# Preparation of a conditioned transformer stack: the orthogonal factor applied in two parts, new step orders, no warm-up matmuls

### Which function is being tuned?

```python
# layer 0: mode_to_rank is 64 x 64, input_basis 64 x 256, output_basis 64 x 256
gram = raw.T @ raw
chol = cholesky(gram + 0.0001 * eye, lower=True)
inv_chol = solve_triangular(chol, eye, lower=True)
q = raw @ inv_chol.T
signs = sign(sum(q * raw, axis=0)); signs[signs == 0] = 1
mtr = q * signs
proj = einsum('bsd,kd->bsk', x, input_basis) * cond_256[:, None, :]
hidden = einsum('bsk,kr->bsr', proj, mtr) * cond_64[:, None, :]
x = x + einsum('bsr,ro->bso', hidden, output_basis)
x = x + L1(x, cond_256)   # conditioned RMS norm, attention, conditioned RMS norm, SwiGLU of 1024
x = x + L2(x, cond_256)   # attention times a coherence gate, plus a field softmax(LN(mlp(cond)) @ pe.T)
x = x + L3(x, mask, cond_256)  # masked attention, RMS norm, scale and shift by the condition
```

### Which lines change?

The factor is no longer put together. Each half is applied without its root: the inverse pivots are used for the Schur complement (`y_over`), the signs come from the pivots, and root, sign and cond_64 become one gain per output row. x and the A half of the product are summed in PSUM ahead of the end of C (`onto_x1`), and the C half is added last; layer 1 reads x1 from PSUM for its squares. The sign test is pivot >= 1e-4 instead of the sum of q times raw. The splits of w_gate and w_hid stand behind the scalings of the A half. The basis tiles have 64 columns or 32 rows instead of a padded 128, and three memsets go. All `busy` calls are gone, and the step lists of tensor, vector, scalar and gpsimd have a new order.

```diff
-SMALL_CLEARS, CLEARS = 11, 23
+SMALL_CLEARS, CLEARS = 8, 20
 ORDER = {
     "tensor": """
-        1.0:ortho 1.0:rank 1.0:cond 1.0:turn 1.1:mix 1.0:xT 1.1:cond 1.0:q 1.0:k 1.1:xT 1.0:v 1.1:q 1.1:k 1.0:smax:0-13 1.1:v
+        1.0:xT 1.1:xT 1.0:q 1.0:k 1.1:q 1.1:k 1.1:v 1.0:smax:0-9 1.0:v 1.0:smax:10-15 1.0:probs:0-3 1.1:smax:0-1 1.0:probs:4-5
...
     "vector": """
-        1.0:top 1.0:ortho 1.0:shares 1.0:cond 1.0:xn 1.1:cond 1.0:xT 1.1:xn 1.0:q 1.0:k 1.1:xT 1.1:q 1.1:k 1.0:smax:0-8 1.0:neg:0
+        1.0:top 1.0:cond 1.1:cond 1.0:xn 1.1:xn 1.0:xT 1.1:xT 1.0:q 1.0:k 1.0:shares 1.1:q 1.1:k 1.0:smax:0-8 1.0:neg:0
...
     "scalar": """
-        1.0:top 1.0:rank 1.0:squares 1.0:turn 1.1:mix 1.0:xT 1.1:squares 1.0:q 1.0:k 1.1:xT 1.1:q 1.1:k 1.0:v 1.1:v 2.0:split
+        1.0:top 1.0:squares 1.1:squares 1.0:xT 1.1:xT 1.0:q 1.0:k 1.1:v 1.1:q 1.1:k 1.0:v 1.0:probs:0-15 1.1:probs:0-7 1.0:wo
...
# VectorE, behind eliminate("A")
+            turn_inverse("A", inv_a_t)
+            pivots_out("A")
+            link(dve.reciprocal(inv_pivots[:], pivots["A"][:]))
+            dve.wait_ge(s_low_out, low_out["y"])
+            mark["y_over"] = note(dve.tensor_scalar(y_over[:], y[:], inv_pivots[:], None, ALU.mult))
...
+            sign("A")
+            dve.wait_ge(s_low, low["schur"])
+            link(dve.scalar_tensor_tensor(gj["C"][:, 0:HC], banks[3][0:HC, 0:HC], -1.0, start_c[:], ALU.mult, ALU.add))
             eliminate("C")
-            inverse(inv_c, inv_c_t)
-            mark["inv_c"] = count[0]
+            turn_inverse("C", inv_c_t)
+            pivots_out("C")
+            sign("C")
+            dve.wait_ge(s_low, low["from_c1"])
+            dve.wait_ge(s_gain, 2)
+            dve.tensor_scalar(from_c[:, 1, :], banks[5][0:HC, 0:S], gain["C"][:, 1:2], None, ALU.mult).then_inc(s_from_c1, 1)
...
                     if what == "cond":
-                        bank = head.wait_filled(dve, n, b, "cond")
-                        dve.wait_ge(*x_loaded.at(b, 16))
-                        dve.tensor_tensor(xres[:, b, :, :], bank[:, :].rearrange("p (t d) -> p t d", t=TC), of.x_in[:], ALU.add)\
-                            .then_inc(x1_ok.of(b), 1)
+                        dve.wait_ge(s_x1, b + 1)
+                        for t in reversed(range(TC)):
+                            if t == 0:
+                                dve.wait_ge(*sq1.at(b, 1))
+                            dve.tensor_copy(xres[:, b, t, :], x1_banks[b][t][:, 0:D]).then_inc(x1_ok.of(b), 1)
# GpSimd
+            def gains(name, k):
+                pool.wait_ge(s_vch, mark[name, "pivots"])
+                pool.tensor_tensor(root[name][:], pivots[name][:], half[0:HC, 0:1], ALU.pow).then_inc(s_root, 1)
+                pool.wait_ge(s_root, k)
+                pool.wait_ge(s_vch, mark[name, "signed"])
+                pool.tensor_tensor(gain[name][:], signed[name][:], root[name][:].to_broadcast([HC, NBATCH]), ALU.mult).then_inc(s_gain, 1)
# ScalarE
+            act.wait_ge(s_low, low["from_a"])
+            act.wait_ge(s_gain, 1)
+            for b in range(NBATCH):
+                act.activation(from_a[:, b, :], banks[4][0:HC, b * S:(b + 1) * S], ACT.Identity, scale=gain["A"][:, b:b + 1]).then_inc(s_low_out, 1)
+            act.wait_ge(s_low, low["u"])
+            act.copy(u[:, :, :], banks[5][0:HC, :].rearrange("p (b s) -> p b s", b=NBATCH)).then_inc(s_low_out, 1)
+            act.wait_ge(s_fs, 1)
+            act.copy(fld[0:NBATCH, 0, :], banks[3][0:NBATCH, S:2 * S]).then_inc(s_scores, 1)
+            for split in SPLITS[1:3]:
+                split_hi(act, *split)
             rest_out(3, len(rests))
+            act.wait_ge(s_low, low["from_c0"])
+            act.wait_ge(s_gain, 2)
+            act.activation(from_c[:, 0, :], banks[4][0:HC, 0:S], ACT.Identity, scale=gain["C"][:, 0:1]).then_inc(s_from_c0, 1)
# TensorE
+            for b in range(NBATCH):
+                pe.wait_ge(*x_loaded.at(b, 16))
+                pe.wait_ge(s_mean, 3)
+                for t in range(TC):
+                    pe.matmul(x1_banks[b][t][:, 0:D], ident[:], own[b].x_in[:, t, :], start=True, stop=False)
+                pe.wait_ge(s_low_out, low_out[f"from_a{b}"])
+                onto_x1(b, from_a, 0, False)
+            pe.wait_ge(s_scores, 1)
             rest(3, len(rests))
             pe.wait_ge(s_lo1, len(rests))
-            def busy(n, bank):
-                for _ in range(n):
-                    pe.matmul(bank[:, :], ident_bf[:], big_k[:, :, :].rearrange("p c s -> p (c s)"), start=True, stop=True)
...
+            pe.wait_ge(s_low_out, low_out["u"])
+            pe.wait_ge(s_vch, mark["C", "inverse"])
+            for b in range(NBATCH):
+                pe.matmul(banks[4 + b][0:HC, 0:S], inv_c_t[:], u[:, b, :], start=True, stop=True).then_inc(s_low, 1)
+            pe.wait_ge(s_from_c0, 1)
+            onto_x1(0, from_c, 1, True).then_inc(s_x1, 1)
+            pe.wait_ge(s_from_c1, 1)
+            onto_x1(1, from_c, 1, True).then_inc(s_x1, 1)
+            pe.wait_ge(*x1_ok.at(1, TC))
+            pe.wait_ge(*sq1.at(1, TC))
```

More of the change, by code:

```diff
@@ L85 @@
 }
-FILL = {
-}
-ONCE = ("turn", "ortho", "top", "shares")
+ONCE = ("top", "shares")
 FI = 0.3 * 0.7
@@ L267, in cond_resid_kernel @@
         pe_t = setup([P, DC, S])
-        w_basis = setup_late([P, DC, P])
-        w_outb = sb("w_outb", [P, D])
+        w_basis = setup_late([P, DC, C])
+        w_outb, rank = sb("w_outb", [HC, 2, D]), sb("rank", [HC, 2, NBATCH])
         w_gate, w_hid = ([sb(f"{name}_{part}", [P, DC, FF], F32R) for part in PARTS] for name in ("w_gate", "w_hid"))
@@ L296, in cond_resid_kernel @@
         cvec = sb("cvec", [P, NV, NBATCH])
-        h_rank = sb("h_rank", [P, S])
         w_mod = sb("w_mod", [CM, 2 * D])
         less_ident = sb("less_ident", [P, P], F32R)
-        gj, gj_row = setup_more([HC, C]), setup_more([HC, C])
+        gj = {"A": setup_more([HC, C]), "C": setup([HC, C])}
+        gj_row = setup_more([HC, C])
         pivot_rows = [setup_more([HC, C]) for _ in range(2)]
[L306 to L311, removed]
+        steps = setup([HC, 3])
+        pivots, twice, root = ({name: setup([HC, 1]) for name in "AC"} for _ in range(3))
+        signed, gain = ({name: setup([HC, NBATCH]) for name in "AC"} for _ in range(2))
+        inv_pivots = setup([HC, 1])
+        cross, y, y_over, m1, inv_a_t, inv_c_t, start_c = (setup([HC, HC]) for _ in range(7))
+        turned = setup([C, 2, HC])
+        from_a, u, from_c = xres[0:HC, :, 1, :], setup([HC, NBATCH, S]), setup([HC, NBATCH, S])
         keys_left = own[0].xn
@@ L322, in cond_resid_kernel @@
         s_vch = sem("s_vch")
-        s_gram, s_cond, s_z, s_turned, s_q = (sem(f"s_{a}") for a in ("gram", "cond", "z", "turned", "q"))
-        s_cvec, s_tanh, s_m1_t, s_first_half, s_turned_t, s_root = (sem(f"s_{a}") for a in ("cvec", "tanh", "m1_t", "first_half", "turned_t", "root"))
-        s_mtr, s_rank, s_tables, s_raw_field, s_var, s_rstd, s_fld, s_fld_t = (sem(f"s_{a}") for a in ("mtr", "rank", "tables", "raw_field", "var", "rstd", "fld", "fld_t"))
+        s_gram, s_cond, s_low, s_low_out, s_x1 = (sem(f"s_{a}") for a in ("gram", "cond", "low", "low_out", "x1"))
+        s_cvec, s_tanh, s_root, s_gain, s_from_c1, s_scores = (sem(f"s_{a}") for a in ("cvec", "tanh", "root", "gain", "from_c1", "scores"))
+        s_tables, s_raw_field, s_var, s_rstd, s_fld, s_fld_t = (sem(f"s_{a}") for a in ("tables", "raw_field", "var", "rstd", "fld", "fld_t"))
+        low = {name: i + 1 for i, name in enumerate(("y", "q_a", "schur", "m1", "t_c", "from_a", "u", "from_c0", "from_c1"))}
+        low_out = {name: i + 1 for i, name in enumerate(("y", "q_a", "m1", "t_c", "from_a0", "from_a1", "u"))}
+        s_from_c0 = sem("s_from_c0")
         s_silu, s_mod_scaled = sem("s_silu"), sem("s_mod_scaled")
@@ L333, in ev @@
             return Event({b: sem(f"{name}_{b}") for b in batches}, per)
[L336 to L339, removed]
+        LATER_ONES = range(1, NBATCH)
+        x_loaded, h_spec_ok, x1_ok = ev("x_loaded", 16), ev("h_spec_ok", 1), ev("x1_ok", TC)
         sq1, ms1, inv1, xn_ok = ev("sq", TC), ev("ms", 1), ev("inv", 1), ev("xn_ok", TC)
@@ L398, in banks_of @@
                     return [(head, what, self.qk_lo, "qk".index(what) + 1)]
[L399 to L405, removed]
+                reader = {"xT": (x_lo[self.n], 1) if self.n > 1 else (self.xt, DC),
                           "v": (v_raw if self.n == 2 else self.vp, 1), "coh1": (c1_ok, DC), "coh2": (ez_ok, 1), "sumv": (share_ok, 1), "yT": (yt_ok, DC)}
@@ L505, in link, with note @@
                 dve.wait_ge(s_vch, count[0])
+            def note(a):
+                count[0] += 1
+                a.then_inc(s_vch, 1)
+                return count[0]
             def eliminate(name):
[L511 to L517, removed]
+                m = gj[name]
+                row_ok = note(dve.stream_shuffle(pivot_rows[0][:], m[:], mask=[0] * 32))
                 bulk_ok = row_ok
```

(69 more changed lines are left out.)

220 lines of the change are left out of this document (87 added, 133 removed).

### What did one profiled run look like?

One profiled execution on the slowest core, in us unless ns is written; L12 is line 12 of the kernel. 1 busy time (PEld: TensorE's weight loads), 2 busy tenths in 40 slices (PEclk: granted clock), 3 DMA queues, 4 the chain that ended last, 5 costly groups with the idle time before them and its releaser, 6 DMA issues.

```text
span 273.6 us, 4729 instructions; the slowest of 8 cores (266.7 to 273.6 us)
## 1 busy us (share of the span) xinstructions
PE 211.6 (77%) x1513; PEld 148.9 (54%) x1513; DVE 191.0 (70%) x885; ACT 117.1 (43%) x257; POOL 62.2 (23%) x87
## 2 busy tenths in 40 slices
PE   0008986947686779879996999999879888879880
PEld 0008342514375654547995997796757555634350
DVE  2999359996346988843737549953993798896074
ACT  1001854421462183765120620178269316575931
POOL 8800100003110000030036000021364314135813
PEclk9999985885789656988998899999999999986998
DMA  3789980000038100000000320028003306000002
GB/s 67 163 108 283 312 295 4 0 4 0 2 118 303 43 1 1 4 4 0 0 2 0 124 109 0 1 78 312 0 2 117 118 2 231 2 5 1 2 0 77
DMA packets 10750, 19.81 MB, mean 72 GB/s; under 512 B 2208, under 2 KB 4324, under 8 KB 10214
## 3 DMA queue, kind: packets, MB, share of 16 engines
q1 hardware_dynamic: 10726, 19.51, 22.7%
HBM read 9.45 MB, written 0.52 MB: 36 GB/s over the span
## 4 chain that ended last, share of the span: by engine, by line
PE 50%; DVE 27%; ACT 7%; issue 6%; POOL 5%; DMA 3%; ACTq 0%; DVEq 0%; POOLq 0%; SPq 0%
PE bank L1445 9%; PE bank L1262 7%; DVE rowmax L669 6%; PE bank L1402 6%; PE bank L1459 4%; PE bank L1385 4%; ACT work L1119 3%; PE bank L1367 3%; DMA cvec<-in_cond_64t 3%; PE bank L1425 3%; PE bank L1269 2%; PE bank L1195 2%; DVE raw L527 2%; DVE raw L535 2%; DVE raw L533 2%
## 5 line engine op out<-in xcount | busy, mean ns | idle before, releaser
L1119 ACT ACTIVATE work<-bank 128x512 f32<-128x512 f32 x84 | 44.1, 616 | 13.0 <-PE bank L1385 12.7
L669 DVE TENSOR_REDUCE rowmax<-bank 128x2 f32<-128x512 f32 x64 | 39.6, 677 | 2.6 <-PE bank L1367 2.4
L1367 PE MATMUL bank<-ks,qs 63*128 63x256 f32 x192 | 23.5, 343 | 9.0 <-DVE rowmax L669 4.5
L1402 PE MATMUL bank<-work,vp 128*32 128x256 f32 x384 | 27.6, 422 | 1.2 <-ACT work L1142 0.9
L1367 PEld LDWEIGHTS bank<-ks,qs 63*128 63x128 f32 x192 | 16.2, 208 | 17.6 <-DVE rowmax L669 6.4
L1385 PE MATMUL bank<-qs,ks 64*128 64x256 f32 x192 | 23.8, 344 | 2.4 <-DVE rowmax L669 0.9
L1385 PEld LDWEIGHTS bank<-qs,ks 64*128 64x128 f32 x192 | 16.2, 212 | 13.7 <-issue 8.6
L666 DVE CUSTOM_DVE_ANT_0 c1t<-bank,big_q 128x256 bf16<-128x256 f32 x64 | 22.9, 420 | 0.0
L688 DVE STREAM_TRANSPOSE raw<-bank 128x512 f32<-128x512 f32 x12 | 8.6, 714 | 17.6 <-PE bank L1402 17.6
L891 POOL TENSOR_TENSOR work<-work,big_k 128x512 f32<-128x512 f32 x12 | 13.6, 1159 | 21.0 <-ACT work L1117 21.0
L1402 PEld LDWEIGHTS bank<-work,vp 128*32 128x32 f32 x384 | 11.4, 118 | 11.1 <-issue 4.6
(11 more groups left out here) (248 smaller groups left out, 482.9 us busy)
## 6 DMA issues: line engine op xcount, KB each, us to landing
qs<-parts SPq DMA_DIRECT2D x18, 256.0 KB, 2.5
ks<-parts SPq DMA_DIRECT2D x18, 256.0 KB, 2.7
staged_in<-in_w_in SPq DMA_DIRECT2D x2, 768.0 KB, 7.1
parts<-in_w_gate SPq DMA_DIRECT2D x1, 1024.0 KB, 13.1
parts<-in_w_hid SPq DMA_DIRECT2D x1, 1024.0 KB, 15.0
w_down<-in_w_down SPq DMA_DIRECT2D x1, 1024.0 KB, 16.6
staged_in<-in_w_in SPq DMA_DIRECT2D x1, 1024.0 KB, 4.8
w_out<-in_w_out SPq DMA_DIRECT2D x3, 256.0 KB, 14.8
```

The costliest lines, as they stand in the source:

```text
L669: a = dve.tensor_reduce(tops.rearrange("p (t a) -> p t a", a=1), bank[:, :].rearrange("p (t s) -> p t s", t=TC), AX, ALU.max)
L1119: act.activation(tile, scores, ACT.Exp, scale=HD ** -0.5).then_inc(L.probs.of(b), 1)
L1367: m = pe.matmul(bank[h][:, t * S:(t + 1) * S], of.qs[at, column, t * P:(t + 1) * P], of.ks[at, column, :], start=True, stop=True)
L1402: m = pe.matmul(pv_bank[HW * i:HW * (i + 1), (k % 2) * S:(k % 2 + 1) * S], of.vp[:, c, DC * (j % HALF) + j // HALF, :], probs_tile(n, b, j ...
```

### How long did it take before?

| | before |
|---|---|
| time, median of 3 runs | 279.73 us (276.19 to 280.31) |
| profiled execution, its time / its span | 275.7 us / 273.6 us |
| TensorE matmul busy | 211.6 us (77%) |
| VectorE busy | 191.0 us (70%) |
| ScalarE busy | 117.1 us (43%) |
| GpSimd busy | 62.2 us (23%) |
| chain that ended last, by engine | PE 50%, DVE 27%, ACT 7%, issue 6%, POOL 5%, DMA 3% |
| spans of the cores | 266.7 to 273.6 us |

### What happened to the run time?

The kernel now needs 3.3% less time.

| | before | after |
|---|---|---|
| time, median of 4 runs on the same chip | 277.96 us (275.46 to 280.31) | 266.51 us (265.69 to 267.77) |
| ratio of the times | | 0.9666 (95% interval 0.9588 to 0.9745) |
| profiled execution, its time / its span | 275.7 us / 273.6 us | 267.77 us / 265.6 us |
| median span of the eight cores | 269.05 us | 259.5 us |
| TensorE / VectorE / ScalarE / GpSimd busy | 211.6 / 191.0 / 117.1 / 62.2 us | 210.7 / 189.5 / 118.7 / 62.0 us |

Two of the four executions of the kernel before (279.73 and 280.31 us) fell into a slower state of the chip, and the ratio leaves them out: it compares 275.46 and 276.19 us with all four of the kernel after. So the kernel is 3.3% faster, about 9 us. No engine does noticeably less work; the work stands closer together.

What follows compares the result with a forecast made beforehand. It took the serial chain of waits ahead of the first attention layer as the bound. Preparation, 2.5 to 3 us, plus new step orders, 1 to 2, gave about -4 to -5 us: 275 us, range 269 to 281.

Steps and rivals of the forecast that it cites:

- The step that failed: Step orders of the layers: 1 to 2 us gained, since the earlier second sequence leaves fewer gaps.
- The preparation: Ahead of the first attention layer: about 2.5 to 3 us gained after the cost of the dropped warm-up.
- 4.8 us were to be removed behind the elimination: From the end of the second Gram block's elimination to conditioned x: 3.3 us instead of 8.1.
- The later start of the second elimination: Second elimination on VectorE: starts about 0.5 us later, as the Schur step has one more hand-over.
- The missing warm-up: First q and k products: run at half rate at first without warm-up products, costing 1.5 to 2 us.
- The way to the other side: Split of w_gate and w_hid, now later, ends near 68 us; kernel takes 283 us; slower by over 2%: chance 0.10.

Runs made afterwards that it cites:

- those up to the border alone: Kernel before with its old preparation, given the new step orders up to the scores of layer 2 and the old orders from there; 268.63 us, ratio 0.9778.

### Why was the prediction wrong?

The forecast was 275 us with a range of 269 to 281; the kernel takes 266.51. The direction was right, the size was not. Two things make up the 8.5 us. The forecast lies 4 to 5 us below 279.73 us, the median known then, while the executions behind the ratio are 275.46 and 276.19; that is some 4 us. And the gain was about 9 us instead of 4 to 5; that is nearly all in one term.

**The main cause.** The larger part of the gain comes from the new step orders alone: put on the old preparation, warm-up included, they took the kernel to 0.9765 of its time (0.9715 to 0.9816), and the stretch from the first row maximum of layer 1 to the last of layer 2 from 116.6 to 110.6 us (medians of the eight cores). Most of that lies at the border of layers 1 and 2. Of these 6.0 us, 3.05 came when only the split of layer 2's weights was moved (ScalarE's copy behind the fifth feed-forward step, GpSimd's subtraction between the two norms; ratio 0.9880), and 2.25 more when the second sequence's transposes and first two feed-forward steps were put ahead of layer 2's first products (ratio 0.9797). The new order of layer 2's own steps is worth another 1.1 us; the parts are from different traces and add up to a little more than the whole. Before, the subtraction, 4.51 us on GpSimd, ran together with two scalings on VectorE, which took 4.81 us in place of 0.61; they delayed the sum that TensorE waited for, TensorE idled for 2.55 us, and the granted clock over the next 8 us was 0.79. With the split moved the idle time was 0.88 us and the clock 1.00. This accounts for some 2.3 of the 3.05 us. The other 0.8 came earlier in layer 1, where ScalarE's copy had stood in front of the first probabilities; no run moved that copy alone, so their cause stays open.

**The step that failed** was "for the new step orders of the layers I count 1 to 2 us more, since the earlier second sequence leaves fewer gaps". Its size was 6 to 7 us, and its reason was wrong too: the new preparation with the old orders brings the second sequence earlier and left that stretch at 115.6 us. In its place the runs showed a hold-up and missing filler work at the border, which the orders remove with either preparation. The term was not read from any row. The chain of waits of the kernel before held the piece it missed, core 7:

```profile
143.35 4.82 DVE raw L722 x2
```

Two vector operations of 128x256 take 4.82 us on the path that ends last. One of the two takes 4.55 of them and the other 0.34, and with the split moved the pair takes 0.61: this is a wait in disguise.

**The preparation** came out near the 2.5 to 3 us forecast, though the terms of that forecast add up to 2.3 to 2.8 us (4.8 - 0.5, less 1.5 to 2), and each of them was off. With the old orders behind, the new preparation gave 0.9889 of the time (0.9806 to 0.9971), some 3 us, and 2.9 us by the stretches. Within it, 4.8 us were to be removed behind the elimination and 4.0 were (14.04 to 10.02 us): each of the eight matmul records onto x1 took 0.47 us (3.72 / 8), and four of them stand ahead of the first sequence's statistics, where two of 0.43 were counted. The later start of the second elimination was put at 0.5 us; its end moved by 0.13 us (61.46 to 61.59), and by 0.2 in the median of the cores. That these misses nearly cancel is luck.

**The missing warm-up** was to cost 1.5 to 2 us through slow q and k products. They did run slower: the stretch from the first q product to the first row maximum grew by 1.15 us, and its granted clock fell from 0.97 to 0.83. But putting warm-up back does not bring the clock back: with nine warm-up matmuls in the changed kernel the clock of that stretch was 0.79, the way to the first q product grew by 1.6 us, and the time was 266.55 us. What raised the clock in the old preparation stays open, as no run took the warm-up out of it. Thin work ahead of the products does not explain it by itself: with the warm-up put back TensorE was busy for all of 60 to 65 us on core 1, and the clock still stayed 0.50 to 70 us.

**The way to the other side**, the split of w_gate and w_hid ending behind the elimination, did not happen: it ended at 57.86 us. The x products in front of it took only 4.2 us (44.03 to 48.27), at a granted clock of 1.00, and the split itself took 9.6 us in place of 11.4 (45.88 to 57.28), as the clock before had been 0.54 from 45 to 50 us. The danger was real all the same. With the warm-up put back, one core of eight had a granted clock of 0.50 from 31 to 55 us; there the split ended 7.1 us behind the elimination and the first q product came 16.3 us behind the elimination and its diagonal, where the median of the cores was 11.6.

**What is left.** From the last row maximum of layer 2 to the end the change gave 1.4 us (69.9 to 68.5), which no run took apart; the new orders on the old preparation had 68.9 there, those up to the border alone 68.4. It goes with the second sequence's steps put ahead at the border: the four kernels without them have 69.9 to 70.1 us there, the seven with them 67.6 to 68.9.

### What carries over to other kernels?

Compare each operation with its fastest copy of the same shape in the same kernel. Here a line of VectorE whose longest duration was over ten times its shortest was being held up by another engine, and its length was no cost of its own. Where long subtractions on GpSimd and scalings on VectorE meet, move the GpSimd work together with the engine that feeds it: moved alone, the hold-up went to another pair of scalings, and the kernel was 1.3% slower. At the border of two layers the first question is whether TensorE has the other sequence's work at hand; with it, a hold-up of 5.94 us cost 0.23 us of idle time, without it 4.81 us cost 2.55 and a low clock behind.

### What did the runs show of the hardware?

VectorE's fp32 scaling of 128x256 from SBUF to SBUF took 0.34 us alone and 4.55 us when a GpSimd subtraction of 128x2048 ran beside it, and its end followed the subtraction's by 0.15 us (142.16 and 142.31 us before, 134.33 and 134.48 in the changed kernel with the subtraction behind the norm). A short operation did the same on its scale: beside a GpSimd addition of 128x512, 1.26 us long, the scaling took 1.34 us. An operation that read PSUM was not held: in the kernel after, core 1, two gated products stood inside the subtraction of 127.48 to 132.04 us and kept their 0.41 us.

```profile
127.57 0.41 DVE L726 SCALAR_TENSOR_TENSOR parts<-parts,bank 128x256 f32<-128x256 f32 x1
128.01 0.42 DVE L730 SCALAR_TENSOR_TENSOR parts<-parts,bank 128x256 f32<-128x256 f32 x1
```

The Trainium skill, page "SBUF — State Buffer", section "Who interferes with whom", describes a pair of SBUF ports that VectorE and GpSimd share, which one instruction keeps for its whole length while the other is fully blocked, and names `tensor_scalar` among the operations that can use it and operations with at most one SBUF input, outside the two-port modes, among those that don't. The traces agree with both: 4.81 us in place of 0.61 for the pair of scalings, and 0.41 us unchanged for the operation with one PSUM input.

At the border of layers 1 and 2 a gap of 2.55 us of TensorE was followed by a granted clock of 0.79 to 0.81 over the next 8 us on all eight cores, one of 0.88 us by 1.00 on all eight. In front of the long one TensorE had been busy without a break (3.70 of the 3.70 us from 137.0 to 140.7 us, core 0) at a clock of 1.00. A gap in between is not decided: the 1.96 us ahead of the first sequence's transposes was followed by 0.79 on four cores of the kernel before and by 1.00 on the other four.
